# Softmax reciprocals of a decoder layer: turned in 32x32 blocks by VectorE and spread by DMA through DRAM

**Profile.** How to read it: one execution, slowest core, us unless ns; L and a number is a source line. 1 busy time by engine, 2 the same in 40 slices (tenths; PEclk the granted TensorE clock), 3 DMA queues, 4 the chain that set the end, 5 groups by cost and what they waited for, 6 DMA issues and landing times.

```text
span 1128.8 us, 27198 instructions
## 1 busy us (share of the span) xinstructions
PE 1056.8 (94%) x8920; PEld 876.2 (78%) x8920; DVE 825.3 (73%) x3306; ACT 760.3 (67%) x2712; POOL 227.9 (20%) x294
## 2 busy tenths in 40 slices
PE   3479999999999999999999999999999999999983
PEld 2367788887878888887888888787888888787762
DVE  4545678778777878777777877877787787778483
ACT  3457767776766768676776777677677767667360
POOL 2030203131120313121130313113031311301111
PEclk9799999999999999999999999999999999999997
DMA  8761706225070703407060430607052250700000
GB/s 256 89 78 27 104 2 74 41 44 71 2 113 2 85 29 54 61 15 100 2 85 29 65 50 28 86 2 103 11 75 40 41 73 1 104 2 1 11 10 10
DMA packets 95482, 58.65 MB, mean 52 GB/s; under 512 B 5872, under 2 KB 94192, under 8 KB 95344
## 3 DMA queue, kind: packets, MB, share of 16 engines
q1 hardware_dynamic: 94912, 56.92, 33.5%
q10 hardware_dynamic: 432, 0.01, 0.0%
HBM read 40.13 MB, written 16.78 MB: 50 GB/s over the span
## 4 chain that ended last, share of the span: by engine, by line
PE 88%; DVE 6%; ACT 2%; DMA 1%; issue 1%; SPq 1%; POOL 0%; DVEq 0%; POOLq 0%; ACTq 0%
PE proj_bank L868 20%; PE probsT_bank L1002 15%; PE out_bank L1034 12%; PE proj_bank L876 10%; PE proj_bank L966 10%; PE score_bank L991 9%; PE proj_bank L922 4%; PE proj_bank L883 3%; PE score_bank L984 3%; DVE probsT L771 2%; DVE masked L733 1%; PE proj_bank L860 1%; DMA k_st<-parts_dram 1%; ACT probs L583 1%; SPq L400 0%
## 5 line engine op out<-in xcount | busy, mean ns | idle before, releaser
L583 ACT ACTIVATE probs<-masked,neg_max 128x128 f32<-128x128 f32 (+1 forms) x1024 | 457.3, 452 | 249.1 <-DVE neg_max L733 247.3
L771 DVE COPY probsT<-probsT_bank 128x384 f32<-128x384 f32 x512 | 259.7, 549 | 42.9 <-PE probsT_bank L1002 42.8
L733 DVE CUSTOM_DVE_ANT_0 masked<-score_bank,alibi 128x128 f32<-128x128 f32 (+1 forms) x512 | 154.9, 354 | 105.9 <-PE score_bank L991 97.4
L1002 PE MATMUL probsT_bank<-ident,probs 128*128 128x128 f32 x1536 | 218.7, 278 | 4.7 <-ACT probs L583 3.5
L733 DVE CUSTOM_DVE_ANT_0 masked<-score_bank,mask 128x128 f32<-128x128 f32 (+1 forms) x512 | 152.5, 355 | 73.2 <-PE score_bank L984 71.6
L1002 PEld LDWEIGHTS probsT_bank<-ident,probs 128*128 128x128 f32 x1536 | 174.0, 141 | 33.0 <-issue 16.2
L583 ACT ACTIVATION_READ_ACCUMULATOR probs<-masked,neg_max 128x1 f32 x1024 | 198.4, 194 | 0.0
L1034 PE MATMUL out_bank<-probsT,v 128*32 128x256 f32 (+3 forms) x2048 | 146.9, 334 | 9.0 <-DVE probsT L771 8.8
L1034 PEld LDWEIGHTS out_bank<-probsT,v 128*32 128x32 f32 (+1 forms) x2048 | 92.6, 124 | 66.8 <-DVE probsT L771 19.5
L436 POOL COPY recip<-recip_h 128x512 f32<-128x512 f32 x80 | 48.9, 611 | 403.3 <-DVE recip_h L752 394.9
L966 PE MATMUL proj_bank<-wo_s,y2T 128*128 128x256 f32 x512 | 120.2, 379 | 0.7 <-ACT recip L531 0.7
(11 more groups left out here) (111 smaller groups left out, 1944.8 us busy)
## 6 DMA issues: line engine op xcount, KB each, us to landing
parts_dram<-parts SPq DMA_DIRECT2D x32, 384.0 KB, 3.3
q_st<-parts_dram SPq DMA_DIRECT2D x96, 128.0 KB, 5.6
k_st<-parts_dram SPq DMA_DIRECT2D x96, 128.0 KB, 9.7
x_in<-in_x SPq DMA_DIRECT2D x16, 256.0 KB, 3.1
c_in<-in_ctx SPq DMA_DIRECT2D x16, 256.0 KB, 3.1
out<-y_out SPq DMA_DIRECT2D x16, 256.0 KB, 2.2
k<-in_wk SPq DMA_DIRECT2D x1, 1024.0 KB, 8.8
v<-in_wv SPq DMA_DIRECT2D x1, 1024.0 KB, 10.9
```

Source lines behind the costliest of these rows:

```text
L583: done = nc.scalar.activation(probs[:, t % HEAD_SLOTS, lo:hi], masked[:, t % 2, lo:hi], ACT.Exp, bias=neg_max[:, t % 2, q:q + 1], scale=-1 ...
L733: done = nc.vector.tensor_tensor_reduce(out=masked[:, t % 2, lo:hi], in0=score_bank[t % 2][:, lo:hi], in1=(mask1 if kind == 1 else alibi[: ...
L771: nc.vector.tensor_copy(probsT[:, copy_slot(t)], probsT_bank[t % 2][:, 0:SC]).then_inc(turned_copied, 1)
L1002: done = nc.tensor.transpose(probsT_bank[t % 2][:, c * P:(c + 1) * P], probs[:, t % HEAD_SLOTS, c * P:(c + 1) * P], ident[:])
```

**Old kernel.**

| | before |
|---|---|
| median of 3 runs | 1130.27 us (1130.24 to 1131.0) |
| profiled execution: its time, its span | 1130.64 us, 1128.8 us |
| granted TensorE clock, mean | 0.983 |
| TensorE busy | 1056.8 us (94%) |
| VectorE busy | 825.3 us (73%) |
| ScalarE busy | 760.3 us (67%) |
| GpSimd busy | 227.9 us (20%) |
| share of the ending chain on TensorE | 88% |

**Reference program.**

```python
x = _layernorm(x + _L0_attn_ref(x, ...))          # 16 heads of 16, causal softmax
x = _layernorm(x + _L0_xattn_ref(x, ctx, ctx, ...))  # 16 heads of 64, causal + alibi softmax
x = _layernorm(x + _L0_ffn_ref(x, ...))           # int8-quantised matmul 256x256
# in each attention:
att = jax.nn.softmax(att, axis=-1)
y = jnp.einsum('bhqk,bhkd->bhqd', att, v)
```

**Change tried.** VectorE writes the reciprocals in another order, turns them in blocks of 32x32 within its own lanes (`nc.vector.transpose`), SyncE stores the turned rows to a tensor in DRAM and loads them back, repeated over the partitions, into `recip`. The five units n1, m0 to m3 go, with GpSimd's `spread`. The division now stands at fixed steps (`DIVIDED`: step to the group's first step). Some other units move by a step, xT from step 9 to step 3, and `COPY_SLOTS` goes from 12 to 10.

```diff
-    (0, "q0", -1), (1, "q1", -1), (3, "m3", -2), (4, "k2", -1), (8, "o2", -2), (9, "xT", 1), (11, "q2", -1),
...
-GROUP_TURNED = {"n1": 8, "m0": 16, "m1": 20, "m2": 24, "m3": -4}
+    (0, "q0", -1), (1, "q1", -1), (3, "xT", 1), (4, "k2", -1), (9, "o2", -2), (11, "q2", -1), (12, "qq", 1),
...
+DIVIDED = {21: 8, 25: 16, 29: 20, 1: -8, 5: -4}
-O2_STEPS = (5, 6, 7, 8)
+O2_STEPS = (6, 7, 8, 9)
-HEAD_SLOTS, COPY_SLOTS = 4, 12
+HEAD_SLOTS, COPY_SLOTS = 4, 10
...
+            def store_recip(i, first):
...
+                o, k, heads = out_parity(first), kind_of(first), group_heads(first)
+                sp.wait_ge(recip_turned, out_use(i, first)[0] + 1)
+                rows = recip_dram[o].rearrange("h (q b r) -> b (h q) r", q=QT, r=32)
+                for m in range(4):
+                    sp.dma_start(rows[m, 0:2 * heads], recip_t[32 * m:32 * m + 2 * heads, o]).then_inc(recip_stored[k], 16)
+            def spread_recip(i, first):
...
+                sp.wait_ge(recip_stored[k], 64 * groups_done(i, first))
+                rows = recip_dram[o].rearrange("(a e) t -> a (e t)", e=2)
+                parts_of = P // (heads // 2)
+                for m in range(heads // 2):
+                    sp.dma_start(recip[m * parts_of:(m + 1) * parts_of, o], rows[m].partition_broadcast(parts_of)
+                                 ).then_inc(recip_loaded[k and 1 + o], 16)
...
             def body(i):          # SyncE; store_parts and load_stack hold the old lines
+                store_recip(i, -4)
                 ...               # issue x_in, c_in
+                spread_recip(i, -4)
+                    store_parts(i, 0)
+                store_recip(i, 8)
+                    store_parts(i, 1)
+                spread_recip(i, 8)
+                    load_stack(i, 0)
+                    load_stack(i, 1)
+                store_recip(i, 16)
+                spread_recip(i, 16)
+                store_recip(i, 20)
+                spread_recip(i, 20)
                 ...               # issue out
+                store_recip(i, 24)
+                spread_recip(i, 24)
...
                 if last:
                     done.then_inc(recip_h_ready, 1)
+                    dve.wait_ge(recip_h_ready, use + 1)
+                    nc.vector.transpose(recip_t[:, o], recip_h[:, o]).then_inc(recip_turned, 1)
...
+            def divide_values(i, first):
...
+                dve.wait_ge(recip_loaded[k and 1 + o], 16 * size // 2 * rounds)
+                dve.wait_ge(pv_done, head_of(i, group_of(first)[1] - 1)[3] + 1)
...
-                elif what in GROUP_TURNED:
-                    first = GROUP_TURNED[what]
-                    pe.wait_ge(recip_ready, out_use(i, first)[0] + 1)
-                    for c in range(2 * QT):
-                        done = nc.tensor.transpose(pb[:, c * P:(c + 1) * P],
-                                                   recip[:, out_parity(first), c * P:(c + 1) * P], ident[:])
```

More of the change, by code:

```diff
@@ L102, in out_use, with kind_of, group_heads, groups_done @@
     return use, True, True
+def kind_of(t):
+    return 0 if t % STEPS < H else 1
+def group_heads(t):
+    return 16 if t % STEPS < H else 4
+def groups_done(i, first):
+    if first < 0:
+        i, first = i - 1, first + STEPS
+    return i + 1 if first < H else 4 * (i - 1) + (first - H) // 4 + 1
 def copy_slot(t):
-    t %= STEPS
-    return t % COPY_SLOTS if t < 24 else t % 8
+    return t % STEPS % COPY_SLOTS
 def slot_free(i, t):
@@ L265, in build @@
         recip_h = sb("recip_h", [P, 2, QT * H])
+        recip_t = sb("recip_t", [P, 2, QT * H])
         recip = sb("recip", [P, 2, QT * T])
@@ L269, in build @@
         parts_dram = nc.dram_tensor("parts_dram", (2, 3, KC, P, T), bf16, kind="Internal").ap()
+        recip_dram = nc.dram_tensor("recip_dram", (2, H, T), f32, kind="Internal").ap()
         score_bank = [bank(f"score_bank{n}") for n in range(2)]
@@ L314, in build @@
         recip_h_ready = sem("recip_h_ready")
-        recip_ready = sem("recip_ready")
+        recip_turned = sem("recip_turned")
+        recip_stored = [sem(f"recip_stored{n}") for n in range(2)]
+        recip_loaded = [sem(f"recip_loaded{n}") for n in range(3)]
         out_taken = sem("out_taken")
@@ L373, in _, with store_parts, load_stack @@
                     sp.dma_start(dst, src).then_inc(loaded, 16)
+            def store_recip(i, first):
+                if not head_of(i, first):
+                    return
+                o, k, heads = out_parity(first), kind_of(first), group_heads(first)
[4 more added lines that the diff above has]
+            def spread_recip(i, first):
+                if not head_of(i, first):
+                    return
+                o, k, heads = out_parity(first), kind_of(first), group_heads(first)
+                sp.wait_ge(recip_stored[k], 64 * groups_done(i, first))
[4 more added lines that the diff above has]
+                                 ).then_inc(recip_loaded[k and 1 + o], 16)
+            def store_parts(i, n):
+                b = i + 1
+                wait_alone(sp, parts_ready, PARTS * b + 3 * n + 3)
+                if there(i):
+                    wait_alone(sp, stacks_loaded, 16 * SLOTS * 2 * b)
+                sp.dma_start(parts_dram[n].rearrange("l c p t -> p (l c) t"),
+                             parts[:, n].rearrange("p l c t -> p (l c) t")).then_inc(parts_stored[n], 16)
+            def load_stack(i, n):
+                b = i + 1
+                st, order = ((q_st, Q_PARTS), (k_st, K_PARTS))[n]
+                wait_alone(sp, parts_stored[n], 16 * b + 16)
+                if there(i):
+                    sp.wait_ge(scores_ready, head_of(i, H - 1)[3] + 1)
+                for s in range(SLOTS):
+                    sp.dma_start(
+                        st[s * D1:(s + 1) * D1],
+                        parts_dram[n, order[s]].rearrange("c (h d) t -> d (c h) t", d=D1),
+                    ).then_inc(stacks_loaded, 16)
             def body(i):
+                store_recip(i, -4)
                 if there(i + 1) and there(i):
@@ L384, in body @@
                     sp.dma_start(c_in[:], tiles(ctx_in[i])).then_inc(c_loaded, 16)
+                spread_recip(i, -4)
                 if there(i + 1):
[L387 to L403, removed]
+                    store_parts(i, 0)
+                store_recip(i, 8)
+                if there(i + 1):
+                    store_parts(i, 1)
+                spread_recip(i, 8)
+                if there(i + 1):
+                    load_stack(i, 0)
[4 more added lines that the diff above has]
+                spread_recip(i, 20)
                 if there(i - 2):
@@ L417, in _ @@
             nc.gpsimd.memset(minus_half[:], -0.5)
+            nc.gpsimd.memset(recip_h[:], 0.0)
             nc.gpsimd.memset(v1[:], 0.0).then_inc(setup_pool, 1)
@@ L426, in deviation @@
                 nc.gpsimd.tensor_tensor(ln_r[n][:], ln_v[n][:], minus_half[:], ALU.pow).then_inc(ln_dev[n], 1)
[L428 to L439, removed]
             def high_less(n, b):
@@ L456, in body @@
                 for t in range(STEPS):
-                    first, end = group_of(t - 1)
-                    if end == t and head_of(i, first) and out_use(i, first)[2]:
-                        spread(i, first)
                     if there(i - 2):
                         b = i - 2
-                        if t == 11:
+                        if t == 12:
                             deviation(1, b)
-                        if t == 16:
+                        if t == 17:
                             pool.wait_ge(xq_steps, 4 * b + 2)
@@ L470, in body @@
                             deviation(2, b)
-                    if there(i - 1) and t == 12:
+                    if there(i - 1) and t == 13:
                         b = i - 1
@@ L528, in unit @@
                     nc.scalar.copy(xT_hl[0][:], pb[:].rearrange("p (k t) -> p k t", k=KC)).then_inc(xT_high, 1)
-                elif what in GROUP_TURNED:
-                    act.wait_ge(full, before + 1)
-                    nc.scalar.copy(recip[:, out_parity(GROUP_TURNED[what])], pb[:]).then_inc(taken, 1)
                 elif what == "vv":
@@ L743, in invert @@
                 use, _, last = out_use(i, first)
+                o = out_parity(first)
                 wait_alone(dve, probs_ready, n + size)
@@ L746, in invert @@
                 if kind == 1:
-                    dst = recip_h[:, out_parity(first), 2 * h:2 * (h + size)]
-                    done = nc.vector.reciprocal(dst.rearrange("p (q j e) -> p q j e", q=QT, e=2),
-                                                of.rearrange("p (e j) q -> p q j e", e=2))
-                else:
-                    dst = recip_h[:, out_parity(first), 0:2 * size]
-                    done = nc.vector.reciprocal(dst.rearrange("p (j q e) -> p j q e", q=QT, e=2),
-                                                of.rearrange("p (j e) q -> p j q e", e=2))
```

(36 more changed lines are left out.)

**Predicted.** The prediction took TensorE to bound the kernel: 1130 - 35 (transpositions) + 77 (late stores) + 22 (x's load) = 1194, rounded down to 1190 us, 8 times in 10 between 1110 and 1225.

**After the run.** Slower: a run takes 8.7% more time than it did.

The changed kernel takes 1229.51 us (median of 4 runs, 1226.9 to 1232.53) against 1130.63 us before: ratio 1.0874, 95% interval 1.0839 to 1.0909, so 98.9 us slower.

The account below looks back on a forecast made before the run.

Parts of the forecast that it names:

- TensorE bounds the kernel, and the 80 sets of transpositions taken away are worth 35 us.: In TensorE's gapless chain of waits, each set of four transpositions of reciprocals costs 0.44 us; removing 80 saves 35 us.
- The stores of heads 0 to 3 land some 10 us after their issue, VectorE waits 9 us, TensorE 5.5.: Second attention, heads 0 to 3: stores issued about 519.5 land near 529; some 3 of 9 us hidden, about 5.5 lost.
- 77 us is what that costs.: At the division of heads 0 to 3, second attention: about 5.5 us lost in each of 14 bodies, 77 us.
- The stores wait because the twelve loads are still in the queue.: On the DMA queue: a transfer issued behind the stack loads takes 9.7 us to land, as twelve loads are still queued.
- x's load behind four stores costs 22 us.: x's load, issued behind four stores that wait for the reciprocal, costs TensorE about 1.5 us in 15 bodies, 22 us.
- The other groups fit.: The groups other than heads 0 to 3 have about 10 us for a round trip of some 8 and should fit.

**Why the prediction was right in its direction and too low in size.**

**The main cause: in each body one group's four stores of reciprocals land 9.9 us after the last of them is issued, where the next group's take 1.3, because the stack loads of the first attention are still on the DMA engines, and VectorE, TensorE and then TensorE's clock pay for it.** Leaving out that one group's transfers brings the kernel from 1229.5 to 1126.9 us; halving what the stack loads move, with all reciprocals still going through DRAM, brings it to 1111.7 us, some 6 us of which the halved loads save at the start by themselves. The result, 1229.5 us, lies just above the forecast's upper bound of 1225 us; 1190 us was given as likeliest.

- *TensorE bounds the kernel, and the 80 sets of transpositions taken away are worth 35 us.* Right in kind, too large. With no reciprocals moved at all the kernel took 1103.8 us, 26 us under the kernel before. TensorE's waits for VectorE's copies of the probabilities between 300 and 900 us went from 3.1 to 13.8 us, so in that stretch about half of what was saved is given back. The copies now stand behind a quantisation that the change moved by a step and that takes 1.37 us there in place of 0.43; that this is the whole of the missing 9 us is not shown.

- *The stores of heads 0 to 3 land some 10 us after their issue, VectorE waits 9 us, TensorE 5.5.* The delays were right nearly to the number: 9.92 us from the last issue to landing, 8.3 us, and 5.85 us in the body looked at. The 5.5 has some luck in it: the prediction's own figures, a spread ready near 533 us and wanted at 523.65, less the slack from 526.8 to 529.98, leave 6.2 us.

- *77 us is what that costs.* **This term of the sum was mis-sized: it measured 102.6 us.** It priced TensorE's idle time and took it to go on at full clock. The idle time came out as priced: of the 78.3 us that TensorE's scores waited in all for VectorE's maxima, 14 waits of 3.5 to 8.4 us, one in a body, make 76.3. What the term left out is the slow work after each gap. There the granted clock was 0.69 over 8.2 us: scores, a projection and six transpositions of probabilities took 5.46 us, and 3.11 us in the kernel without this group's transfers. That is 2.35 us a body, 33 us in 14 bodies, if the others are like this one; the scores behind all 14 gaps took 1.61 to 1.65 us, against 0.93 later in the body looked at. Idle time and low clock make 109 us, against 102.6 measured. In the kernel before, TensorE was busy 596.6 of the 600 us from 300 to 900, at a granted clock of 1.00, so this cost stood in none of its rows. The Trainium skill's page "TensorE: Matmul & The Clock Gate", section "HAM oscillation — how this bites in real kernels", tells of a matmul kernel whose TensorE waits for a transfer in each pass of a loop and starts each pass at the low clock. The trace agrees: 0.69 after the gap, 1.00 ahead of it, in a body that repeats every 70 us.

- *The stores wait because the twelve loads are still in the queue.* The loads are the reason, the queue is not. With these stores and loads issued on ScalarE's queue, which held nothing else, the stores still took 8.1 us and the loads 5.9, and the kernel 1185.7 us. With the twelve issues ahead of them kept but half as much to move, the stores had landed 2.6 us after the first was issued, against 11.0 us in the changed kernel. The Trainium skill's page "DMA: Bandwidth & Descriptors", section "Queues, rings and completion order", says that SyncE's and ScalarE's queues are rings on the same 16 engines, and that a transfer's semaphore increment lands only after every earlier write of that engine, across its queues. The trace agrees with the first (8.1 us on a queue of its own); no run here tells the waiting of the data from that of the increment.

- *x's load behind four stores costs 22 us.* It cost next to nothing: in the changed kernel TensorE waited for it 0.6 us in all between 300 and 900 us. From the reciprocal to x's landing the sum had 5.8 us (its terms add to 5.9, and the 1.8 us by which x would be late it took as 1.5); in the body looked at it was 4.7 (593.12 to 597.8), as the four stores were issued in 1.28 us and not in 2.0, and x landed in 2.8 us. And TensorE came to x 4.6 us after that reciprocal, not 4.05, so that x landed just in time.

- *The other groups fit.* Nearly. Without the group of heads 0 to 3, the remaining four took 23.1 us (1126.9 against 1103.8): of that 14.2 us lie between the first and the last division of the first attention (950.0 against 935.8 us), the rest at the two ends. With the stack loads halved and all five groups sent, that stretch took 941.6 us, so that most of the 14.2 us goes with the stack loads too; the rest is not explained.

The two errors, 26 us more for the late group and 9 us less gained, outweigh the 22 us that were put down to x's load; what is left, 23 us, is the four groups that were priced at nothing.

**What to carry to other kernels.**

Here the landing time of a small transfer followed what was in flight when it was issued (9.9 us behind the stack loads, 1.3 us without), not what it moved. Before a dependence is sent through DRAM, look for the large transfers that overlap it in the kernel's period, on any queue, and time the trip behind those. Price an idle gap of a TensorE that was always busy with the slow work after it: here 2.35 us on top of some 5.4 us. And a saving on the bounding engine, here 26 of 35 us, is worth only what the engines that feed it let through: where steps are moved, look at which instruction of VectorE now stands ahead of the one that TensorE waits for.

**What the runs showed of the hardware that was not expected.**

Halving the stack loads did more than halve their time: from issue to landing the loads of q went from 4.9 to 2.4 us and those of k from 8.9 to 2.5 us. The page's DMA issues of the kernel with half the stacks:

```profile
q_st<-parts_dram SPq DMA_DIRECT2D x96, 64.0 KB, 2.4
k_st<-parts_dram SPq DMA_DIRECT2D x96, 64.0 KB, 2.5
```

In the full size the later loads land later than the earlier ones, so that a backlog has grown over the twelve issues; with half of it q and k land alike. The small stores of the reciprocals meet that backlog, or its absence. The packets of SyncE's queue filled 36.0% of the 16 engines' span in the changed kernel and 19.8% with half the stacks, though only 16% of the bytes were gone (78.44 to 65.86 MB).

One instruction of VectorE has two durations, by what GpSimd does. The quantisation to `xq` (128x512, bf16 from f32) ran 16 times in each kernel. Before, 14 of them began while GpSimd was idle and took 0.43 us, and two began during an instruction of GpSimd and took 1.37 and 1.39 us. In the changed kernel it is the other way round: 14 began during an instruction of GpSimd and took 1.37 to 1.38 us, two while it was idle and took 0.43. The long ones end some 0.3 us after the instruction of GpSimd that was running when they began. The rows fit without exception, but no run set them apart on purpose.
